# Attention projections and output products as three fp16 products of split operands, in an eight-core transformer-tower kernel

### What is the reference?

```python
mu = jnp.mean(X, axis=-1, keepdims=True)
var = jnp.mean(jnp.square(X - mu), axis=-1, keepdims=True)
Xn = (X - mu) * jax.lax.rsqrt(var + LN_EPS) * ln_w + ln_b
qkv = jnp.einsum('bsd,df->bsf', Xn, W_in)          # D = 512, three outputs of 512
Q, K, V = jnp.split(qkv, 3, axis=-1)
...
Q, K = (_rope(Q), _rope(K))
scores = jnp.einsum('bhqd,bhkd->bhqk', Q, K) / jnp.sqrt(jnp.float32(Dh))
probs = jax.nn.softmax(scores, axis=-1)
ctx = jnp.einsum('bhqk,bhkd->bhqd', probs, V)
ctx = ctx.transpose(0, 2, 1, 3).reshape(B, S, D)
out = jnp.einsum('bsd,df->bsf', ctx, W_out)
return out + X
```

### Which lines change?

Nine of the twelve projections (all but Q, K and V of the first token tile of channel 0) and both channels' output products are computed as three fp16 matmuls each: high times high, high times low of the weights, low of the data times high. The high part is a cast to fp16, the low part the difference, also in fp16, written over the fp32 original's place. ScalarE casts the three column groups of `W_in`, GpSimd subtracts those of Q, VectorE those of K and V; ScalarE casts and GpSimd subtracts `W_out`. The token tiles and the contexts are split too: for channel 0 contexts ScalarE and GpSimd, for channel 1 ScalarE and VectorE. Some work changes place in the engines' lists.

```diff
--- before.py
+++ after.py
@@ -180,7 +180,7 @@
 
 
-    def __init__(self, nc, ctx, io):
+    def __init__(self, nc, ctx, io, k_place, v_place):
         def sb(name, shape, dt=F32):
@@ -190,7 +190,28 @@
         self.ln = sb("attn_ln", [P, 2, KD])
         self.wi, self.wo = sb("wi", [P, KD, 3 * D]), sb("wo", [P, KD, D])
+        q_high = sb("wi_q_high", [P, KD, D], F16)
+        self.highs = [x.rearrange("p (k f) -> p k f", k=KD) for x in (q_high[:].rearrange("p k f -> p (k f)"), k_place, v_place)]
+        self.lows = [self.columns(n).bitcast(F16).rearrange("p k (f w) -> p k f w", w=2)[:, :, :, 0] for n in range(3)]
+        self.high_done, self.low_q_done, self.low_done = sem("attn_high"), sem("attn_low_q"), sem("attn_low")
         self.loaded, self.out_loaded, self.ln_loaded = sem("attn_loaded"), sem("attn_out_loaded"), sem("attn_ln_loaded")
+
+    def columns(self, n):
+        return self.wi[:, :, n * D:(n + 1) * D]
+
+    def high(self, act, n):
+
+        if n == 0:
+            act.wait_ge(self.loaded, 16 * KD)
+        act.copy(self.highs[n], self.columns(n)).then_inc(self.high_done, 1)
+
+    def low(self, eng, n):
+
+        eng.wait_ge(self.high_done, n + 1)
+        eng.tensor_tensor(self.lows[n], self.columns(n), self.highs[n], ALU.subtract).then_inc((self.low_q_done, self.low_done, self.low_done)[n], 1)
+
+    def low_ready(self, pe, n):
+        pe.wait_ge(*((self.low_q_done, 1), (self.low_done, 1), (self.low_done, 2))[n])
 
@@ -215,6 +236,9 @@
         self.xh = ctx.enter_context(nc.sbuf_tensor("xh", [P, TT, D], F32))
         self.xT = ctx.enter_context(nc.sbuf_tensor("xT", [P, KD, S], F32))
+        halves = self.xT[:].bitcast(F16)
+        self.x_high, self.x_low = ([halves[:, :, 2 * P * t + P * i:2 * P * t + P * (i + 1)] for t in range(TT)] for i in range(2))
+        self.x_whole = [self.xh[:, t, :].rearrange("p (k q) -> p k q", k=KD) for t in range(TT)]
         self.transposed, self.out, self.projected = (
@@ -524,6 +548,8 @@
                 if k == 6:
                     first_tile.to_sbuf(act)
+                if k == STEPS - 1:
+                    attn.high(act, 0)
                 for i in {4: (0,), 5: (1,), 6: (2,), 7: (3,)}.get(k, ()):
@@ -754,7 +780,10 @@
                      (sb(f"key_sums{i}", [P, 2 * S])[:] for i in range(4))]
         cf = sb("cf", [P, 2, S])
-        CT = sb("CT", [P, 4, S])
+        CT, CT_high = sb("CT", [P, 4, S]), sb("CT_high", [P, 4, S], F16)
+        CT_low = CT[:].bitcast(F16).rearrange("p g (q w) -> p g q w", w=2)[:, :, :, 0]
+        wo_high = [x[:].rearrange("p a b c -> p (a b c)").bitcast(F16).rearrange("p (k f) -> p k f", k=2) for x in (ro1, ro2)]
+        wo_low = wo[:].bitcast(F16).rearrange("p k (f w) -> p k f w", w=2)[:, :, :, 0]
 
@@ -764,6 +793,8 @@
         a_rope = [sem("a_rope0"), sem("a_rope1")]
         a_hi, a_dup = sem("a_hi"), sem("a_dup")
+        a_whi, a_wlo, a_chi, a_clo = sem("a_whi"), sem("a_wlo"), sem("a_chi"), sem("a_clo")
+        a_xhi, a_xlo = sem("a_xhi"), [sem("a_xlo0"), sem("a_xlo1")]
         a_lo = [sem("a_lo0"), sem("a_lo1")]
@@ -839,6 +870,21 @@
             return c == B - 1
 
+        def context_high(eng, c, g):
+
+            eng.wait_ge(a_ctx, 4 * c + g + 1)
+            (eng.copy if g < 3 or c == 0 else eng.tensor_copy)(CT_high[:, g, :], CT[:, g, :]).then_inc(a_chi, 1)
+
+        def context_low(eng, c, g):
+
+            eng.wait_ge(a_chi, 4 * c + g + 1)
+            eng.tensor_tensor(CT_low[:, g, :], CT[:, g, :], CT_high[:, g, :], ALU.subtract).then_inc(a_clo, 1)
+
+        def x_low(eng, b, t):
+
+            eng.wait_ge(a_xhi, TT * b + t)
+            eng.tensor_tensor(first_tile.x_low[t], first_tile.x_whole[t], first_tile.x_high[t], ALU.subtract).then_inc(a_xlo[b], 1)
+
         CHANNELS_HERE = [(0, (True, False)), (1, (False, True))]
@@ -858,6 +904,8 @@
             pool.memset(front.half[:], -0.5).then_inc(a_set, 1)
             front.arctanh.constants(pool)
+            pool.wait_ge(first_tile.projected, 1)
+            attn.low(pool, 0)
             pool.wait_ge(a_set, 1)
@@ -879,6 +927,8 @@
                 first, second, third = (slice(w, w + 1) for w in range(3))
                 if c == 0:
+                    for t in range(TT):
+                        x_low(pool, 1, t)
                     for _ in range(Arctanh.HALVINGS - 1):
@@ -906,6 +956,11 @@
                     front.arctanh.halve(pool, third)
                 if c == 0:
+                    for i in range(2):
+                        pool.wait_ge(a_whi, i + 1)
+                        pool.tensor_tensor(wo_low[:, 2 * i:2 * i + 2, :], wo[:, 2 * i:2 * i + 2, :], wo_high[i], ALU.subtract).then_inc(a_wlo, 1)
+                    for g in range(4):
+                        context_low(pool, c, g)
                     front.arctanh.start(pool, second)
@@ -922,11 +977,21 @@
                 ins.then_inc(ring_full[s], 1)
 
+            def project_whole(bank, t, n):
+
+                tok, cols = slice(t * P, (t + 1) * P), slice(n * D, (n + 1) * D)
+                for k in range(KD):
+                    ins = pe.matmul(ps[:, bank, :], xT[:, k, tok], wi[:, k, cols], start=(k == 0), stop=(k == KD - 1))
+                return ins
+
             def project(bank, t, n, ks=range(KD)):
 
-                tok, cols = slice(t * P, (t + 1) * P), slice(n * D, (n + 1) * D)
+                attn.low_ready(pe, n)
+                x_high, x_low, w_high, w_low = first_tile.x_high[t], first_tile.x_low[t], attn.highs[n], attn.lows[n]
                 for k in ks:
-                    ins = pe.matmul(ps[:, bank, :], xT[:, k, tok], wi[:, k, cols], start=(k == 0), stop=(k == KD - 1))
+                    pe.matmul(ps[:, bank, :], x_high[:, k, :], w_high[:, k, :], start=(k == 0), stop=False)
+                    pe.matmul(ps[:, bank, :], x_high[:, k, :], w_low[:, k, :], start=False, stop=False)
+                    ins = pe.matmul(ps[:, bank, :], x_low[:, k, :], w_high[:, k, :], start=False, stop=(k == KD - 1))
                 return ins
@@ -962,7 +1027,14 @@
 
             def values(t):
-                project(CTX0 + t, t, 2).then_inc(a_v, 1)
+                (project if t else project_whole)(CTX0 + t, t, 2).then_inc(a_v, 1)
+
+            def output_product(bank, t, k):
+
+                tok, w_high, w_low = slice(t * P, (t + 1) * P), wo_high[k // 2][:, k % 2, :], wo_low[:, k, :]
+                pe.matmul(ps[:, bank, :], CT_high[:, k, tok], w_high, start=(k == 0), stop=False)
+                pe.matmul(ps[:, bank, :], CT_high[:, k, tok], w_low, start=False, stop=False)
+                return pe.matmul(ps[:, bank, :], CT_low[:, k, tok], w_high, start=False, stop=(k == KD - 1))
 
@@ -971,6 +1043,7 @@
                 values(0)
                 pe.wait_ge(ring_free[first_s], 1)
+                pe.wait_ge(a_xlo[0], 1)
                 project_qk(r, 2)
@@ -988,21 +1061,21 @@
                         pe.wait_ge(ring_free[s], m)
                     if t == 0:
-                        pe.wait_ge(attn.out_loaded, 16)
-                        pe.wait_ge(a_ctx, 4 * (c - 1) + k + 1)
-                    ins = pe.matmul(ps[:, bank, :], CT[:, k, t * P:(t + 1) * P], wo[:, k, :], start=(k == 0), stop=(k == KD - 1))
+                        pe.wait_ge(a_wlo, k // 2 + 1)
+                        pe.wait_ge(a_clo, 4 * (c - 1) + k + 1)
+                    ins = output_product(bank, t, k)
                     if k == KD - 1:
...
 
                     for k in ks:
-                        pe.wait_ge(a_ctx, 4 * c + k + 1)
+                        pe.wait_ge(a_clo, 4 * c + k + 1)
                         for t in range(2):
...
                             if k == 0:
                                 pe.wait_ge(ring_free[s], m)
-                            ins = pe.matmul(ps[:, bank, :], CT[:, k, t * P:(t + 1) * P], wo[:, k, :], start=(k == 0), stop=(k == KD - 1))
+                            ins = output_product(bank, t, k)
                             if k == KD - 1:
@@ -1026,9 +1099,10 @@
                         output(*divmod(j, KD))
                     if nxt and j in (3, 5, 7):
+                        pe.wait_ge(a_xlo[1], (1, 1, 2)[j // 2 - 1])
                         project_qk(r, j // 2 - 1)
 
-                    if c == 0 and j == 3:
+                    if c == 0 and j == 5:
                         weights.sum_partitions(pe, 1)
@@ -1126,9 +1200,12 @@
                 act.wait_ge(ring_full[s], n + 1)
                 for k in range(KD):
-                    ins = act.activation(xT[:, k, t * P:(t + 1) * P], ps[:, bank, k * P:(k + 1) * P], ACT.Identity,
+                    ins = act.activation(first_tile.x_whole[t][:, k, :], ps[:, bank, k * P:(k + 1) * P], ACT.Identity,
                                          scale=ln[:, 0, k:k + 1], bias=ln[:, 1, k:k + 1])
                 ins.then_inc(ring_free[s], 1)
+                act.wait_ge(ring_free[s], n + 1)
+                act.wait_ge(a_xhi, 1 + t)
```

(50 more changed lines are left out.)

### Where does the old version spend its time?

How to read it: one execution, slowest core, us unless ns; L and a number is a source line. 1 busy time by engine, 2 the same in 40 slices (tenths; PEclk the granted TensorE clock), 3 DMA queues, 4 the chain that set the end, 5 groups by cost and what they waited for, 6 DMA issues and landing times.

```text
span 254.1 us, 5102 instructions; the slowest of 8 cores (240.9 to 254.1 us)
## 1 busy us (share of the span) xinstructions
PE 197.6 (78%) x1972; PEld 101.5 (40%) x1972; DVE 206.9 (81%) x347; ACT 161.2 (63%) x241; POOL 165.5 (65%) x256
## 2 busy tenths in 40 slices
PE   0102037765798999799999999699999999999881
PEld 0001006443553466444544755245444444544440
DVE  4899998999947857857699789969997767989873
ACT  2894636849940367976746594599245888777530
POOL 1868888449908888707858877479886575754400
PEclk9999999988999888888888888758888888888899
DMA  6897895000018940400745056400000000010021
GB/s 94 236 339 289 261 303 194 3 5 3 5 23 212 319 137 0 166 3 0 181 150 168 0 166 113 137 1 3 0 0 3 0 1 0 0 44 0 0 81 43
DMA packets 7654, 23.38 MB, mean 92 GB/s; under 512 B 1600, under 2 KB 1728, under 8 KB 6464
## 3 DMA queue, kind: packets, MB, share of 16 engines
q1 hardware_dynamic: 7632, 23.08, 30.4%
HBM read 19.67 MB, written 1.05 MB: 82 GB/s over the span
## 4 chain that ended last, share of the span: by engine, by line
PE 57%; DVE 16%; ACT 8%; POOL 8%; issue 8%; DMA 2%; SPq 0%; POOLq 0%; DVEq 0%; ACTq 0%
PE ps L929 16%; PE ps L1794 10%; PE ps L1064 4%; PE ps L1085 4%; PE ps L1005 4%; PE ps L1782 3%; PE ps L961 3%; PE ps L1019 2%; PE ps L437 2%; DMA mats<-c_mats 2%; DVE mneg L1294 2%; DVE ps L683 2%; PE ps L1069 2%; DVE w L686 2%; PE ps L993 2%
## 5 line engine op out<-in xcount | busy, mean ns | idle before, releaser
L929 PE MATMUL ps<-wi,xT 128*128 128x512 f32 x80 | 43.3, 690 | 0.7 <-ACT xT L1129 0.7
L1794 PE MATMUL ps<-w,wi 128*128 128x512 f16 x128 | 34.6, 436 | 0.0
L169 ACT ACTIVATE slot<-slot,w_inv 128x2048 f32<-128x2048 f32 x12 | 23.6, 2002 | 7.6 <-DVE w_inv L165 7.6
L1737 POOL TENSOR_TENSOR f_u3b<-f_vb,wi 128x512 f32<-128x512 f32 x15 | 19.3, 1287 | 11.6 <-DVE f_vb L1916 6.9
L929 PEld LDWEIGHTS ps<-wi,xT 128*128 128x128 f32 x80 | 16.4, 218 | 18.2 <-issue 16.9
L1794 PEld LDWEIGHTS ps<-w,wi 128*128 128x128 f16 x128 | 13.7, 109 | 19.3 <-issue 18.4
L408 PE MATMUL ps<-va,mats 128*128 128x256 f32 x16 | 7.3, 563 | 16.6 <-DVE va L654 16.6
L1294 DVE TENSOR_REDUCE mneg<-ps 128x4 f16<-128x1024 f32 x16 | 19.0, 1214 | 0.8 <-PE ps L1019 0.8
L437 PE MATMUL ps<-w 128*32 128x32 f32 x512 | 11.5, 210 | 8.9 <-DVE w L686 4.4
L1170 ACT ACTIVATE PT<-ps 128x1024 f32<-128x1024 f32 x16 | 15.5, 1022 | 2.7 <-PE ps L1085 2.7
L437 PEld LDWEIGHTS ps<-w 128*32 128x32 f32 x512 | 10.4, 120 | 14.1 <-issue 12.0
(11 more groups left out here) (259 smaller groups left out, 564.9 us busy)
## 6 DMA issues: line engine op xcount, KB each, us to landing
slot<-L_ffn_w SPq DMA_DIRECT2D x12, 1024.0 KB, 7.4
wi<-L_attn_W_in SPq DMA_DIRECT2D x4, 768.0 KB, 9.8
f_re<-w SPq DMA_DIRECT2D x4, 288.0 KB, 3.1
f_im<-w SPq DMA_DIRECT2D x4, 288.0 KB, 3.4
wo<-L_attn_W_out SPq DMA_DIRECT2D x1, 1024.0 KB, 7.8
wi<-L_ffn_g SPq DMA_DIRECT2D x1, 1024.0 KB, 9.6
out<-X SPq DMA_DIRECT2D x4, 256.0 KB, 2.0
small<-s4d_c SPq DMA_DIRECT2D x1, 512.0 KB, 5.9
```

The lines of the kernel that those rows point to most:

```text
L169: act.activation(self.piece(i), self.piece(i), ACT.Tanh, scale=self.inv[:, w:w + 1]).then_inc(self.squashed, 1)
L929: ins = pe.matmul(ps[:, bank, :], xT[:, k, tok], wi[:, k, cols], start=(k == 0), stop=(k == KD - 1))
L1737: pool.tensor_tensor(u3[:, cols], v[:, cols], g3[:, cols], ALU.mult).then_inc(K["f_u3"], 1)
L1794: ins = pe.matmul(ps[:, 2 * i + j % 2, :], qT[:, t, i, k, :], wT[:, k, 512 * j:512 * j + 512], start=(k == 0), stop=(k == KD - 1))
```

### How fast was the old version?

| | before |
|---|---|
| median of 3 runs | 256.68 us (256.65 to 257.37) |
| profiled execution, its own time | 255.9 us |
| span of the profiled core (first to last instruction) | 254.1 us |
| TensorE busy | 197.6 us (78%) |
| VectorE busy | 206.9 us (81%) |
| ScalarE busy | 161.2 us (63%) |
| GpSimd busy | 165.5 us (65%) |
| granted TensorE clock of that core, mean | 0.866 of full |
| chain of waits, by engine | TensorE 57%, VectorE 16%, ScalarE 8%, GpSimd 8%, issue 8%, DMA 2% |

### What did the forecast say?

The prediction took TensorE to bound attention. Its terms, 2 + 2.5 - 2.2 + 1.1 less about 1 at channel 0's outputs, summed to +2.4 us, for a forecast of 259 us, range 251 to 265.

### What happened to the run time?

Change in run time: +4.6%.

| | before | after |
|---|---|---|
| median, paired runs on one chip | 257.0 us (256.65 to 257.37, 4 runs) | 268.62 us (267.74 to 270.21, 4 runs) |
| ratio | | 1.0459, 95% interval 1.0405 to 1.0513 |
| profiled execution, its own time / span | 255.9 / 254.1 us | 268.3 / 266.2 us |
| TensorE, VectorE busy | 197.6, 206.9 us | 189.8, 213.9 us |
| ScalarE, GpSimd busy | 161.2, 165.5 us | 173.3, 182.8 us |

Repeated there, the changed kernel took 266.49 us, ratio 1.0867 (1.0797 to 1.0937).

A forecast was written before the change was run, and what follows sets the result against it.

The forecast's parts named there:

- What TensorE saves: Projections and output products: 1.05 us less per product of four, 13.7 us off TensorE in all, expected to be eaten by other engines.
- The opening: VectorE's subtractions of K and V come ahead of its evacuations, so stacking starts some 2 us later.
- The rotation and the first exponentials: GpSimd's subtractions of channel 1's token tiles move its rotation from 115.93 to about 122, ScalarE's exponentials from 123.39 to about 128.
- The stretch to channel 1: After the first exponentials TensorE regains some 3 us of projections, leaving +2; ScalarE's casts then add about 2.5.
- The step that failed: End of channel 0: ScalarE casts contexts before four passes of 2.1 us that TensorE's next sum waits for, about +2.5 us.
- The return in channel 1: Channel 1's output products give 2.2 us back, half of it (1.1) lost to VectorE, which is full there.
- some 1 us at channel 0's outputs: Channel 0's output products: about 1 us taken off the sum.
- The base: Attention taken as bounded by TensorE: lines 929 and 1005 hold 19.9% of the chain of waits, some 50 of 254.1 us.

### Why was the prediction wrong?

The main cause: the split gives GpSimd about 13 us of subtractions (4.1 for the weights of Q, 2.3 for two token tiles, 4.2 for W_out, 2.6 for four contexts) and puts them, with waits for ScalarE's casts, ahead of work of the list that ScalarE and VectorE wait for. With GpSimd's nine halvings (small instructions, some 4.5 us each time) left out, 12.1 us of the changed kernel's 266.5 went away and only 0.7 of the kernel before's 245.5: of a loss of 21.0 us, on chips where the kernel before keeps its clock, 11.4 hang on the length of GpSimd's list. The other 9.6 stay without the halvings. On their chain of waits stand longer lists of ScalarE and VectorE, but also GpSimd's own subtraction of W_out (4.6 us, for which TensorE in the end waits); how they share out was not measured.

Point by point, on the traced cores, where the span grew by 12.1 us (254.1 to 266.2) and the forecast had 2.4:

- **What TensorE saves was sized right and was not gained.** A product of four fp32 matmuls takes 4.20 us, one of twelve fp16 matmuls 3.15. TensorE was even 0.75 us ahead at the transposed maxima (119.46 us against 120.21) and then idled 6.4 us up to 130.79, because ScalarE's exponentials waited for GpSimd's rotation. The split of the output products alone made the kernel 4.4% slower, although it takes a quarter off them as well.
- **The opening: forecast some 2 us, measured 2.5** (99.57 against 97.11). VectorE's two subtractions of 2.5 us come ahead of its evacuations.
- **The rotation and the first exponentials: forecast 122 and 128 us, measured 124.79 and 129.72.** The mechanism was right, and the delay came out 1.7 us larger (6.3 for 4.6).
- **The stretch to channel 1: three projections cheaper, ScalarE's casts dearer.** The forecast had 3 us less and 2.5 more here and came to +4.5 where channel 1 begins. Between the first exponentials of channel 0 and those of channel 1 the time shrank from 42.3 us to 41.4, and channel 1 began 5.4 us late. The balance held within 1 us; the excess had been brought along from the rotation.
- **The step that failed: at the end of channel 0 the forecast counted ScalarE's casts alone and put GpSimd's subtractions of W_out and the contexts, and what stands behind them in its list, at nothing, without a reason.** GpSimd comes there 6.0 us late, idles 4.7 us for the cast of W_out and subtracts for 6.7, and only then starts the second weight's chain: at 157.56 us in place of 140.07, 17.5 late. Behind that chain and the start of the third stands the inverse deviation, which VectorE's list has ahead of the evacuations of channel 1's contexts: 180.36 us against 167.50, 12.9 late, and VectorE idles 9.1 us for it. The kernel before had 3.1 us of slack between the two chains. So the delay grew from 5.4 to 12.9, by 7.5 us, where the forecast had no term. Following what stands behind the added work in the same engine's list, and not only what waits for its result, would have shown it.
- **The return in channel 1, 2.2 us less 1.1, and some 1 us at channel 0's outputs, did not come.** From the deviation (+12.9) to the feed-forward (+12.6) 0.3 us came back. VectorE's own list, with four subtractions and a cast more, stands on the chain of waits there.
- **The base was read from one core.** The forecast started from TensorE as the bound of attention, by a chain of waits with 16.4% in the projections. The profiled core of the kernel before had a mean granted clock of 0.866, and 0.81 from 75 to 184 us, between the levels of 1.2 and 2.4 GHz. Core 3 of the same execution had 0.968 and a span of 242.5 us, and there the projections are 7% of the chain and GpSimd leads it with 28% (as it does on all six cores at 0.955 or more). The loss on that core is 19.1 us. A slowed TensorE in the kernel before hid part of the price: that kernel took 257.0 us in the paired runs and 245.5 on chips where all cores kept their clock, the changed one 268.6 and 266.5.

Bringing the deviation forward in GpSimd's list, by 7.4 us, returned 1.3 us in all: channel 1's own deviation then came at 203.07 in place of 203.77, behind the small chains that had been pushed back. Bringing the rotation forward too returned 0.5 us. With the same work in GpSimd's idle stretches the kernel took 262.5 us, 4.0 less. It was therefore no single misplaced instruction but the list as a whole, its waits included. On a core at full clock the kernel before had next to no room for more: there the deviation came at 159.49 us at the end of GpSimd's list, and with the halvings left out at 160.32, because VectorE's statistics were not ready sooner.

The two parts cost alike: with the output products back in fp32 the changed kernel took 255.9 us, with them alone split in the kernel before it took 256.3, against 245.5.

Open: how the 9.6 us share out between ScalarE's and VectorE's passes and GpSimd's subtractions, and what the kernel would take with the subtractions on another engine. Neither was tried.

### What carries over to other kernels?

A product of split operands trades one engine's passes for casts and subtractions on three others; before it is made, follow each added instruction down its own engine's list to the next thing that another engine waits for, and compare the delay with the idle time there (here 3.1 us against 17.5). Reordering a list without shortening it moved the wait here and did not remove it (1.3 and 0.5 us returned): look whether the last consumer of the list comes earlier, not whether the first one does. Read the chain of waits on cores at full clock as well as on the slowest one: here the slowed core showed TensorE as the limit (57%), and a core at 0.97 showed GpSimd and VectorE (28% and 26%).

### What did the runs show of the hardware?

One GpSimd subtraction of 128x512 that took 1.16 us in the kernel before took 6.82 us in the opening. GpSimd, and then VectorE, on the profiled core of the changed kernel:

```profile
83.80 6.82 POOL L866 TENSOR_TENSOR qs<-qk,qs 128x512 f16<-128x512 f32 x1 [0.73 <-ACT qs L1214]
```

```profile
83.54 2.54 DVE L211 TENSOR_TENSOR wi<-wi,first_of_third 128x2048 f16<-128x2048 f32 x1
85.98 1.20 DVE L176 TENSOR_SCALAR w<-slot 128x2048 f16<-128x2048 f32 x1
87.11 2.53 DVE L211 TENSOR_TENSOR wi<-wi,z 128x2048 f16<-128x2048 f32 x1
```

It starts at 83.80, while VectorE runs two subtractions of 128x2048 with a rounding pass between them, back to back from 83.54 to 89.6, and ends 1.0 us after the last of them. On each of the eight cores one of the two subtractions of this tile took 6.8 to 7.0 us. The Trainium skill, "SBUF — State Buffer", Who interferes with whom, says that a VectorE instruction with two SBUF inputs contends with a GpSimd instruction that reads SBUF, and calls the port pair that the two share an exclusive lock. The trace agrees, and shows more than one instruction's wait: GpSimd stood for three in a row, 5.7 us more than its own time. It was not this that cost the time: TensorE stood 1.7 us ahead of the first half of the stacking (91.83), just behind GpSimd's second subtraction, but the second half (99.57) waited for VectorE, and the chain of waits passes there through VectorE's own subtractions.

A chain of 11 GpSimd instructions on 128x1 elements takes 4.5 us (157.84 to 162.35 us in the changed kernel), about as long as a subtraction of 128x2048 (4.1 us). Nine such chains fill some 40 us of GpSimd's list, three times what the splits added.

TensorE's granted clock fell where it idled. On the traced core of the changed kernel it idled 6.4 us up to 130.79 and had a clock of 0.53 from 130 to 137 us, mostly 1.2 GHz. The scores, six matmuls of a projection, contexts and key sums took 6.54 us there (130.79 to 137.33), and the same instructions behind them, at 0.81, 4.45 (137.33 to 141.78): 2.1 us on the chain of waits, out of the 3 that the split of three projections gives.

Busy time of TensorE, its granted clock and the rest in two stretches of core 3, kernel before and then after (columns: stretch, us, then busy us of TensorE, its weight loads, VectorE, ScalarE, GpSimd, then the clock, the share of the DMA engines and GB/s):

```profile
120.00:135.00 15.00, 14.12 (x125) 7.03 (x124) 14.00 (x13) 9.50 (x14) 12.28 (x9) 1.00 0.59 179
75.00:184.00 109.00, 96.59 (x638) 49.84 (x637) 96.98 (x142) 72.51 (x81) 85.64 (x159) 0.97 0.37 103
```

```profile
120.00:135.00 15.00, 6.35 (x33) 3.04 (x34) 9.36 (x9) 9.50 (x11) 13.28 (x18) 0.77 0.48 140
75.00:204.00 129.00, 96.68 (x706) 50.22 (x704) 102.91 (x151) 84.03 (x100) 100.69 (x169) 0.89 0.28 87
```

From 120 to 135 us it was busy 14.12 of 15 us at 1.00 (2.4 GHz), and after the change, with the idle time around it, 6.35 us at 0.77, part of the stretch at 1.2 GHz. From the opening to a few us into the feed-forward TensorE's busy time was 96.59 us before and 96.68 after, at a mean clock of 0.97 and 0.89, although every split product has a quarter less to do. Estimated from these rows, the lower clock behind the new waits took back about what the splits had saved on this core; no run held the clock fixed to show it by itself.
